# Another opening for a fused transformer layer: f32 weight loads beside casting ones, and a first tile turned on TensorE

### What does this kernel compute?

```python
def _L0_attn_ref(x, Wq, bq, Wk, bk, Wv, bv, Wo, bo):
    query, keyp, value = x @ Wq + bq, x @ Wk + bk, x @ Wv + bv
    fmap = lambda t: jax.nn.elu(t) + 1.0
    Q, K = fmap(query), fmap(keyp)
    KV, Ksum = jnp.sum(K * value, axis=1), jnp.sum(K, axis=1)   # over a sequence of 2048
    Z = 1.0 / (Q * Ksum[:, None, :] + 1e-06)
    return jax.nn.gelu((Q * KV[:, None, :] * Z) @ Wo + bo)

def _L0_ffn_ref(x, weight, aux_weight1, aux_weight2, bias):
    h = x @ weight @ aux_weight1 @ aux_weight2
    return jnp.tanh(h + bias)

x = x + 0.5 * ffn(layernorm(x))
x = x + attn(layernorm(x))
x = x + 0.5 * ffn(layernorm(x))
```

### What was edited?

A1 and A2 are loaded by SyncE as f32, into the buffers that x uses later, and cast to bf16 by ScalarE and VectorE; Wt alone is still cast by GpSimd's DMA queue, in two column halves. The first tile of x is loaded between the halves of A2. P is computed with all eight row groups per chunk, and the seventh block of the first norm is turned on TensorE too (NPE is 7). The second norm of the first four blocks is computed by GpSimd (`norm2_first`), its blocks are turned by TensorE (`u2_transpose`) and evicted by ScalarE (`u2_out`). A seventh FFN block runs before the loop, whose step 0 has none, and the lead of the norms and statistics in the loop's first steps is changed to suit. The core of the diff:

```diff
-NPE = 6
+NPE = 7
+    A1F = [XR[c // 4][:, D * (c % 4): D * (c % 4) + D] for c in range(NCH)]
+    A2F = [XR[2 - c // 4][:, D * (c % 4): D * (c % 4) + D] for c in range(NCH)]
     def kbank(c):
-        return PP[1 + c % 2][:, 0:512]
+        return PP[2 - c % 2][:, 0:512]
...
     def sync_program(s):
         for c in range(NCH):
-            s.wait_ge(s_w1[2][c], 16)
-        load_x(0)
+            s.dma_start(out=A1F[c], in_=a1_d[128 * c: 128 * c + 128, :]).then_inc(s_a1[c], 16)
+        for c in range(NCH):
+            if c >= 4:
+                s.wait_ge(a_cast, c + 1)
+                s.wait_ge(v_cast, c + 1)
+            s.dma_start(out=A2F[c], in_=a2_d[128 * c: 128 * c + 128, :]).then_inc(s_a2[c], 16)
+            if c == 3:
+                s.wait_ge(a_cast, 4)
+                s.wait_ge(v_cast, 4)
+                load_x(0)
...
+        s.wait_ge(a_cast, NCH + 4)
+        s.wait_ge(v_cast, NCH + 4)
+        load_x(1)
...
     def gpsimd_program(g):
         for c in range(NCH):
-            load_chunk(W2, a1_d, c, s_w1[0][c], 0, 512)
-            load_chunk(W1, wt_d, c, s_w1[0][c], 0, 512)
+            load_chunk(W1, wt_d, c, s_wt0[c], 0, 512)
         for c in range(NCH):
-            load_chunk(W2, a1_d, c, s_w1[1][c], 512, D)
-        for c in range(NCH):
-            load_chunk(W1, wt_d, c, s_w1[2][c], 512, D)
-        for c in range(NCH):
-            load_chunk(W3, a2_d, c, s_a2[c])
+            load_chunk(W1, wt_d, c, s_wt1[c], 512, D)
...
+        def norm2_first(b):
+            if b < 2:
+                g.wait_ge(p_t1, b + 3)
+            else:
+                g.wait_ge(p_t2, b - 1)
+            g.wait_ge(g_r2, b + 1)
+            g.tensor_scalar(out=U[2 + b % 2], in0=XR[0][:, D * b: D * b + D], scalar1=rs[2][b][:, 2:3],
+                            scalar2=rs[2][b][:, 1:2], op0=ALU.add, op1=ALU.mult).then_inc(g_n2, 1)
...
         g.wait_ge(p_pt, 16)
-        g.wait_ge(s_x[1], 16)
+        g.wait_ge(s_a2[7], 16)
         load(W1, wk_d, s_wk)
         load(W2, wv_d, s_wv)
...
     def tensor_program(t):
+        def u2_transpose(q):
+            t.wait_ge(g_n2, q + 1)
+            if q < 2:
+                t.wait_ge(a_t1, NPE - 1 + q)
+            else:
+                t.wait_ge(a_t2, q - 1)
+            for c in range(NCH):
+                ins = t.transpose(out=psT[(NPE + q) % 2][:, 128 * c: 128 * c + 128],
+                                  in_=U[2 + q % 2][:, 128 * c: 128 * c + 128], identity=ibf)
+            ins.then_inc(p_t2, 1)
...
         u1_transpose(5)
-        for b in range(3, NPE):
-            ffn1(b)
+        u1_transpose(6)
+        ffn1(4)
+        u2_transpose(0)
+        u2_transpose(1)
+        ffn1(5)
+        u2_transpose(2)
+        ffn1(6, between=3)
...
             v_chunk(k, 2 * q)
-            if j + 6 < NB:
+            if 1 <= j < NB - 6:
                 ffn1(j + 6)
...
     def scalar_program(a):
+        for c in range(NCH):
+            a.wait_ge(s_a1[c], 16)
+            a.activation(out=W2[:, D * c: D * c + 512], in_=A1F[c][:, 0:512], func=AF.Copy).then_inc(a_cast, 1)
...
+        def a2_cast(c):
+            a.wait_ge(s_a2[c], 16)
+            a.activation(out=W3[:, D * c: D * c + D], in_=A2F[c], func=AF.Copy).then_inc(a_cast, 1)
...
+        def u2_out(q):
+            a.wait_ge(p_t2, q + 1)
+            a.activation(out=U2F[0].rearrange("p (c t) -> p c t", t=TILE)[:, :, 128 * q: 128 * q + 128],
+                         in_=psT[(NPE + q) % 2].rearrange("p (c t) -> p c t", t=128), func=AF.Copy).then_inc(a_t2, 1)
...
     def vector_program(v):
+        for c in range(NCH):
+            v.wait_ge(s_a1[c], 16)
+            v.tensor_copy(out=W2[:, D * c + 512: D * c + D], in_=A1F[c][:, 512:D]).then_inc(v_cast, 1)
...
         bias1(0)
+        resid1(0)
         bias1(1)
-        resid1(0)
         stats2(0)
+        resid1(1)
         bias1(2)
-        resid1(1)
+        norm1(6)
         stats2(1)
         bias1(3)
         resid1(2)
+        norm1(7)
+        resid1(3)
         stats2(2)
-        resid1(3)
         stats2(3)
         bias1(4)
-        stats1(6)
+        stats1(8)
+        bias1(5)
+        bias1(6)
         resid1(4)
-        norm1(6)
+        norm1(8)
+        resid1(5)
         stats2(4)
```

More of the change, by code:

```diff
@@ L77, in build_program @@
     psT = [HB[6 + i].bitcast(BF16) for i in range(2)]
+    A1F = [XR[c // 4][:, D * (c % 4): D * (c % 4) + D] for c in range(NCH)]
+    A2F = [XR[2 - c // 4][:, D * (c % 4): D * (c % 4) + D] for c in range(NCH)]
     sem = nc.alloc_semaphore
     s_ibf, s_bcol, s_bf, s_bo = sem("s_ibf"), sem("s_bcol"), sem("s_bf"), sem("s_bo")
-    s_w1 = [[sem(f"s_w1_{h}_{c}") for c in range(NCH)] for h in range(3)]
+    s_a1 = [sem(f"s_a1_{c}") for c in range(NCH)]
+    s_wt0 = [sem(f"s_wt0_{c}") for c in range(NCH)]
+    s_wt1 = [sem(f"s_wt1_{c}") for c in range(NCH)]
     s_a2 = [sem(f"s_a2_{c}") for c in range(NCH)]
@@ L100, in build_program @@
     a_nb = sem("a_nb")
+    a_cast, v_cast = sem("a_cast"), sem("v_cast")
+    p_t2, a_t2, g_n2 = sem("p_t2"), sem("a_t2"), sem("g_n2")
     a_pt, a_m, a_t1, a_th1, a_n2, a_kr = (sem(n) for n in ("a_pt", "a_m", "a_t1", "a_th1", "a_n2", "a_kr"))
@@ L151, in kbank, with due, lead_n1, lead_s1 @@
     def kbank(c):
-        return PP[1 + c % 2][:, 0:512]
+        return PP[2 - c % 2][:, 0:512]
     def vbank(c):
-        return PP[1 + c % 2][:, 512:1024]
+        return PP[2 - c % 2][:, 512:1024]
+    ACT_A2, DVE_A2 = (0, 2, 4, 6), (1, 3, 5, 7)
+    def due(lead, j):
+        return range(lead(j - 1) + 1, min(lead(j) + 1, NB))
+    def lead_n1(j):
+        return max(j + 7, 8) if j < 7 else j + 8
+    def lead_s1(j):
+        return j + 8 if j < 6 else j + 9
+    def lead_s2(j):
+        return j + 5 if j < 1 else j + 6
+    def lead_n2(j):
+        return j + 4 if j < 2 else j + 5
     def sync_program(s):
-        s.dma_start(out=ibf, in_=ibf_d).then_inc(s_ibf, 16)
-        for n in ("bq", "bk", "bv"):
-            s.dma_start(out=bcol[n], in_=bcol_d[n]).then_inc(s_bcol, 16)
         def load_x(k):
@@ L167, in sync_program @@
         for c in range(NCH):
-            s.wait_ge(s_w1[2][c], 16)
-        load_x(0)
+            s.dma_start(out=A1F[c], in_=a1_d[128 * c: 128 * c + 128, :]).then_inc(s_a1[c], 16)
[8 more added lines that the diff above has]
+                load_x(0)
+        s.dma_start(out=ibf, in_=ibf_d).then_inc(s_ibf, 16)
+        for n in ("bq", "bk", "bv"):
+            s.dma_start(out=bcol[n], in_=bcol_d[n]).then_inc(s_bcol, 16)
+        s.wait_ge(a_cast, NCH + 4)
+        s.wait_ge(v_cast, NCH + 4)
+        load_x(1)
         s.dma_start(out=BF, in_=brow_d["bfn"].partition_broadcast(128)).then_inc(s_bf, 16)
-        for c in range(NCH):
-            s.wait_ge(s_a2[c], 16)
-        load_x(1)
         s.wait_ge(s_wv, 16)
@@ L183, in sync_program @@
                     s.dma_start(out=Q0F[i], in_=u2sp[0][:, 2 * D * i: 2 * D * i + 2 * D]).then_inc(s_q0f, 16)
-            for q in range(4):
-                s.wait_ge(s_u2t[q], 16 * (k + 1))
+            if k == 0:
+                s.wait_ge(a_t2, 4)
+            else:
+                for q in range(4):
+                    s.wait_ge(s_u2t[q], 16 * k)
             s.dma_start(out=u2sp[k], in_=U2F[k % 2]).then_inc(s_u2st[k % 2], 16)
@@ L188, in sync_program @@
                 s.wait_ge(s_y1st[k % 3], 16 * (k // 3 + 1))
-                s.wait_ge(a_n2, 4 * (k + 1))
+                if k == 0:
+                    s.wait_ge(g_n2, 4)
+                else:
+                    s.wait_ge(a_n2, 4 * k)
                 load_x(k + 3)
@@ L201, in sync_program @@
             s.wait_ge(s_u2st[i], 16 * (NT // 2))
-        s.wait_ge(a_n2, NB)
+        s.wait_ge(a_n2, NB - 4)
         load_y1(0)
@@ L262, in rstd_ln2 @@
             g.wait_ge(v_s2, b + 1)
-            if b >= 4:
-                g.wait_ge(a_n2, b - 3)
+            if 4 <= b < 8:
+                g.wait_ge(g_n2, b - 3)
+            elif b >= 8:
+                g.wait_ge(a_n2, b - 7)
             g.tensor_tensor(out=r[:, 1:2], in0=r[:, 0:1], in1=c_mhalf, op=ALU.pow).then_inc(g_r2, 1)
-        for b in range(4):
-            rstd_ln1(b)
+        def norm2_first(b):
+            if b < 2:
+                g.wait_ge(p_t1, b + 3)
+            else:
+                g.wait_ge(p_t2, b - 1)
+            g.wait_ge(g_r2, b + 1)
+            g.tensor_scalar(out=U[2 + b % 2], in0=XR[0][:, D * b: D * b + D], scalar1=rs[2][b][:, 2:3],
+                            scalar2=rs[2][b][:, 1:2], op0=ALU.add, op1=ALU.mult).then_inc(g_n2, 1)
+        rstd_ln1(0)
+        rstd_ln1(1)
         g.wait_ge(p_pt, 16)
-        g.wait_ge(s_x[1], 16)
+        g.wait_ge(s_a2[7], 16)
         load(W1, wk_d, s_wk)
         load(W2, wv_d, s_wv)
+        rstd_ln1(2)
+        rstd_ln1(3)
         rstd_ln1(4)
         rstd_ln1(5)
-        for b in range(4):
-            rstd_ln2(b)
         rstd_ln1(6)
+        rstd_ln1(7)
+        rstd_ln2(0)
+        norm2_first(0)
+        rstd_ln2(1)
+        norm2_first(1)
```

(209 more changed lines are left out.)

### Where does the old version spend its time?

The page is one execution under the profiler, slowest core; times in us unless marked ns, Lnnn a source line. Parts: engine busy times, 40 slices in busy tenths (PEclk is TensorE's granted clock), DMA queues, the critical chain, the costliest instruction groups (busy, mean ns, idle before and its releaser), DMA issues.

```text
span 1467.0 us, 22446 instructions; the slowest of 8 cores (1456.1 to 1467.0 us)
## 1 busy us (share of the span) xinstructions
PE 1402.4 (96%) x6448; PEld 628.5 (43%) x6448; DVE 1154.7 (79%) x2016; ACT 815.2 (56%) x1144; POOL 373.9 (25%) x446
## 2 busy tenths in 40 slices
PE   6964999999999999999999899999999999999997
PEld 2431444444444444444444344444444444444443
DVE  0455888888888888898755688888888888888888
ACT  0233454544444454545465667676777676767773
POOL 5101122222122122222100333223333332233333
PEclk9986999999999999999999899999999999999999
DMA  9797667999977766673371424455444445454424
GB/s 131 185 211 171 194 185 167 188 212 211 173 194 197 192 190 144 168 194 108 94 244 32 142 64 159 151 165 172 147 132 132 149 160 151 165 173 155 131 88 151
DMA packets 234713, 233.78 MB, mean 159 GB/s; under 512 B 200288, under 2 KB 204384, under 8 KB 226528
## 3 DMA queue, kind: packets, MB, share of 16 engines
q1 hardware_dynamic: 28032, 168.88, 31.5%
q10 hardware_dynamic: 196416, 48.78, 21.4%
q0 software_dynamic: 10144, 14.68, 7.0%
HBM read 114.34 MB, written 83.89 MB: 135 GB/s over the span
## 4 chain that ended last, share of the span: by engine, by line
PE 86%; DMA 3%; DVE 2%; ACT 2%; issue 2%; POOL 1%; DVEq 1%; ACTq 1%; POOLq 0%
PE pp L353 41%; PE pp L376 15%; PE pp L522 14%; PE pp L499 13%; PE pp L336 2%; PE pp L324 2%; DMA uf<-u 1%; DMA u2f<-u 1%; DMA W<-A 1%; DVEq L888 1%; POOL W L236 1%; ACTq L661 0%; ACT rr L672 0%; ACT er L714 0%; DVE er L1006 0%
## 5 line engine op out<-in xcount | busy, mean ns | idle before, releaser
L353 PE MATMUL pp<-u2f,W 128*128 128x512 bf16 x3008 | 668.9, 380 | 23.3 <-DMA u2f<-u 22.5
L353 PEld LDWEIGHTS pp<-u2f,W 128*128 128x128 bf16 x3008 | 294.5, 98 | 379.7 <-issue 26.1
L376 PE MATMUL pp<-Mb,uf 128*128 128x512 bf16 x1024 | 234.0, 382 | 9.0 <-DMA uf<-u 9.0
L522 PE MATMUL pp<-Mb,uf 128*128 128x512 bf16 x1024 | 231.5, 382 | 11.5 <-DMA uf<-u 8.2
L499 PE MATMUL pp<-W 128*128 128x512 bf16 x960 | 209.8, 379 | 0.5 <-DVE W L1021 0.5
L522 PEld LDWEIGHTS pp<-Mb,uf 128*128 128x128 bf16 x1024 | 98.6, 98 | 140.9 <-issue 29.0
L648 ACT ACTIVATE nb<-rs 128x1 f32<-128x1 f32 x64 | 18.8, 294 | 249.3 <-issue 134.0
L376 PEld LDWEIGHTS pp<-Mb,uf 128*128 128x128 bf16 x1024 | 100.6, 98 | 131.4 <-issue 13.4
L296 POOL TENSOR_SCALAR rs<-mv 128x1 f32<-128x1 f32 x64 | 30.6, 478 | 464.0 <-DVE mv L889 462.0
L258 POOL TENSOR_TENSOR rs<-rs,c_mhalf 128x1 f32<-128x1 f32 x64 | 66.0, 1030 | 305.4 <-DVE rs L903 305.4
L733 ACT ACTIVATE tr<-tr 128x1024 f32<-128x1024 f32 x64 | 67.8, 1059 | 135.2 <-DVE tr L1027 128.5
(11 more groups left out here) (63 smaller groups left out, 1531.4 us busy)
## 6 DMA issues: line engine op xcount, KB each, us to landing
xr<-x SPq DMA_DIRECT2D x16, 2048.0 KB, 11.2
y1sp<-xr SPq DMA_DIRECT2D x16, 2048.0 KB, 7.8
xr<-y1sp SPq DMA_DIRECT2D x16, 2048.0 KB, 8.2
out<-xr SPq DMA_DIRECT2D x63, 512.0 KB, 2.8
u2sp<-u2f SPq DMA_DIRECT2D x16, 1024.0 KB, 5.1
u2f<-u2sp SPq DMA_DIRECT2D x15, 1024.0 KB, 11.0
W<-A POOLq DMA_DIRECT2D x16, 128.0 KB, 12.1
W<-Wt POOLq DMA_DIRECT2D x16, 128.0 KB, 14.1
```

Of the source, the lines that this page charges most:

```text
L353: ins = t.matmul(out=bank, lhsT=w[:, D * d + 128 * c: D * d + 128 * c + 128], rhs=fm[:, TILE * d: TILE * d + TILE], start=(d == 0), stop=( ...
L376: ins = t.matmul(out=F1PAIR(b)[:, 512 * h: 512 * h + 512], lhsT=UF[b % 4][:, 128 * c: 128 * c + 128], rhs=Mb[:, D * c + 512 * h: D * c + 5 ...
L522: ins = t.matmul(out=fpair(k, q)[:, 512 * h: 512 * h + 512], lhsT=UF[b % 4][:, 128 * c: 128 * c + 128], rhs=Mb[:, D * c + 512 * h: D * c + ...
```

### How long did it take before?

| | before |
|---|---|
| median of 3 runs | 1469.63 us (1466.16 to 1470.79) |
| the profiled execution | 1468.52 us |
| its span on the slowest core | 1467.0 us |
| TensorE matmuls busy | 1402.4 us (96%) |
| VectorE busy | 1154.7 us (79%) |
| ScalarE busy | 815.2 us (56%) |
| GpSimd busy | 373.9 us (25%) |
| TensorE in the chain that ended last | 86% of the span |
| TensorE busy, 0 to 20 us | 9.7 of 20 us |
| TensorE busy, 100 to 120 us | 0 of 20 us |
| granted clock, 110 to 120 us | 0.50 of full speed |
| TensorE busy, 120 to 150 us | 20.9 of 30 us, at clock 0.78 |
| TensorE busy, 150 to 200 us | 50.0 of 50 us, at clock 1.00 |

### What was predicted before the run?

TensorE was taken as the bound, with two holes in front. Gains of 16, 3.6, 9.0 and some 3 us (slow clock), less 4 us of early loop waits, gave about 28 us: 1442 us, range 1431 to 1456 us.

### Faster or slower?

Change in run time: -0.45%.

The changed kernel took 1464.66 us (median) against 1468.83 us of the kernel before in the same runs, a ratio of 0.9955 (95% interval 0.9937 to 0.9974): faster by 0.45%, where 1.9% was forecast. (In some executions, one of six of the changed kernel among them, the cores of one die ran at a lower clock and took longer: the medians hold these, the ratios leave them out, and the rows of the experiment that loads Wt first are of a core of the other die.)

What follows compares the result with a forecast made beforehand.

Steps and rivals of the forecast that it cites:

- the gain of 9.0 us for the wait for DMA-turned input behind the hole: First FFN, behind the hole at the first K chunk: TensorE's 9.0 us wait for DMA-turned rows was counted as gained.
- 4 us of waits early in the loop: Early loop steps: a loss of 4 us set against the gains, while VectorE works off its backlog.
- P ends near 43 us: Opening loads: P was to end near 43 us instead of 46.5 us, a small gain.
- The first half: P's first half: to end near 27 us if the two queues interleave well, near 32 us if Wt's other half goes first.
- The second half: P's second half: to add some 14 us after the first half.
- the forecast's 104 us: Start of the first K chunk: near 104 us instead of 120 us, a gain of 16 us.
- some 61 us: P's end to first K chunk: 51 us unbroken TensorE work, about 6 us for added block and turns, 4 us waiting for VectorE.
- the hole of 22.55 us: Before the first K chunk, at 97.5 us: TensorE waits 22.55 us for the DMA turns of the first normed tile.
- The path to a slower kernel: Shared queues stretch P to 55 us, VectorE's added work delays the first K chunk to 125 us; 1478 us; slower 0.05.

Runs made afterwards that it cites:

- the experiment that loads Wt first: The changed kernel with SyncE's loads of A2 and the first x held until all of Wt had landed; ratio 0.9922 to the kernel before, from two executions.
- the longer lead: The changed kernel with the first norm's lead of the kernel before (step j norms block j + 8) and block 9's statistics made ahead of the loop; 1452.21 us, 0.9889.

### Why was the prediction wrong?

Faster was right; 1442 us was not: the kernel took 1464.66 us, 0.9955 of the time before. The main cause is a loss in the loop that the forecast had put at 4 us. By FFN block 7 the changed kernel was 17.8 us ahead (140.9 against 123.1 us, mean of six cores); by block 36 12.7 us of that were gone, 11.4 us of them between blocks 9 and 16. There TensorE waits for the DMA turns of blocks 10 and 14 (5.22 and 2.88 us on the slowest core), and behind the first wait the clock was granted at a mean of 0.70 of full speed for 5 us. With nothing changed but two loads of x held until the turns of these two blocks had landed, the kernel took 1448.11 us, a ratio of 0.9863.

- **The step that failed** is the gain of 9.0 us for the wait for DMA-turned input behind the hole, with only 4 us of waits early in the loop, VectorE's, set against it. The 9.0 us belonged to block 6, which TensorE turns now, and they went. But the later blocks are still turned by DMA, and the change itself lets the first norm run one block less ahead (step j norms block j + 7 instead of j + 8, in steps 1 to 6). The waits for such turns came back at blocks 10 and 14, 8.1 us in all on the slowest core. Block 10's turn was issued 6.3 us ahead of its use instead of 19 us, behind a 2 MB load of x, and took 11.36 us instead of 3.0 us. In the kernel before, the load of a tile of x ran beside a turn too (10.2 us for block 11's), but 18 us of lead hid it. Giving back one step of lead alone also took both waits away: 1452.21 us, 0.9889.
- **"P ends near 43 us"** was mis-sized too: 54.1 us on the mean of six cores. The first half came at 31.0 us, inside the stated 27 to 32 us. The second half was put at 14 us of TensorE's work and took 23 us, for its half of Wt had to share the engines with A2 and the first x and came at 41 GB/s; with those held back it came at 101 GB/s and P ended at 42.4 us. The sum had counted the bytes that P needs, not all that were under way.
- **What the late P cost** is less than its 8.7 us (54.1 against 45.4 us, means of six cores). With the old loads put back alone, the first K chunk started at 105.2 us instead of 112.4 us, near the forecast's 104 us; the ratio was 0.9925, with an interval that overlaps that of 0.9955. Beside the held loads of x, putting them back changed the ratio from 0.9863 to 0.9851, within the intervals. In the kernel before, the new loading alone cost nothing (0.9984): there TensorE waited for the first tile's DMA turns either way, 12.0 us instead of 22.5 us.
- **From P's end to the first K chunk** the forecast had some 61 us (57 us of work, 4 us of waiting). That was right within 3 us: 58.3 us on the slowest core, with 1.30 us of waiting for GpSimd's norm. The mechanism of the new turning held: the hole of 22.55 us went, and since the new loads alone gave nothing clear of the noise (0.9984) and the new turning with the old loads gave 0.9925, the gain comes from the turning.
- **Which core was read.** The forecast took its holes, 22.55 and 9.0 us, from the slowest core. On the mean of six cores the first K chunk of the kernel before started at 117.3 us, not at 120.05 us; about 3 us of the forecast gain at the first K chunk were that core's own.

The path to a slower kernel named a P stretched to 55 us. That came (55.3 us on the slowest core), but VectorE did not hold the first K chunk: it started at 113.60 us, not at 125 us.

What stays open: with the old loads put back and the loads of x held, both losses undone, the kernel took 1447.34 us, about 5 us more than the forecast. TensorE's waits for VectorE early in the loop there (1.65 and 2.02 us on its slowest core) are about the 4 us that the forecast had allowed for them, so they do not explain it. The 3 us of the slowest core's own hole may be a part; the rest was not taken apart.

### What carries over to other kernels?

When a stage is made faster, ask of every transfer behind it how far ahead of its use it is issued and what else is issued just before it: here a DMA turn of 10 to 13 us beside a 2 MB load was hidden by 16 to 18 us of lead, and one of 11 us was on the path at 6 us. Count the bytes of all queues that are filled at the same time, not only those that the next stage needs, and let what is needed last be issued last. Take the size of a hole from several cores where the cores differ.

### What did the runs show of the hardware?

A DMA turn of one 128 x 1024 bf16 block took 3.0 us with no bulk load in flight and 11.36 us when issued 2.3 us behind a 2 MB load from another queue; holding that load brought it to 3.4 us. Beside the same kind of load a turn took 10.2 us in the kernel before and 13.2 us with the longer lead. Of two queues with work, the plain one (4 KB rows) held 68.3% of the DMA engines and the casting one 28.5%; the casting queue moved 41 GB/s then, and 101 GB/s with 70.6% of the engines: 143 GB/s by its share both times. After a wait of 5.22 us, the next 16 matmuls of TensorE took 5.10 us, at a mean granted clock of 0.70 of full speed over 5 us; after a wait of 2.88 us on the same core 16 took 3.61 us.
